# GpSimd zeroes v's heads behind three blocks' powers and the output bias; VectorE takes the first entry norm ahead of the second statistics; TensorE folds ffn1's bias later

**Trace summary.** The page is one execution under the profiler, slowest core; times in us unless marked ns, Lnnn a source line. Parts: engine busy times, 40 slices in busy tenths (PEclk is TensorE's granted clock), DMA queues, the critical chain, the costliest instruction groups (busy, mean ns, idle before and its releaser), DMA issues.

```text
span 156.7 us, 5641 instructions; the slowest of 8 cores (153.3 to 156.7 us)
## 1 busy us (share of the span) xinstructions
PE 145.4 (93%) x2334; PEld 101.5 (65%) x2334; DVE 90.2 (58%) x236; ACT 77.7 (50%) x187; POOL 52.5 (34%) x66
## 2 busy tenths in 40 slices
PE   6919999999689999999999999999999999999990
PEld 2407675967548756567856655654658888999980
DVE  1879089597589560458891525062446947662263
ACT  0301389968741493256878312806375221468930
POOL 8985693203182330330704300170435510020020
PEclk9996599999999999999999999999999999999999
DMA  4899951322001030000000000000012134236001
GB/s 127 181 292 336 330 159 69 73 59 82 4 20 55 4 67 8 0 4 4 6 2 0 4 4 0 0 0 6 0 33 71 67 105 117 88 102 197 4 0 38
DMA packets 5369, 10.66 MB, mean 68 GB/s; under 512 B 856, under 2 KB 1760, under 8 KB 5344
## 3 DMA queue, kind: packets, MB, share of 16 engines
q1 hardware_dynamic: 5040, 9.96, 22.2%
q10 hardware_dynamic: 304, 0.34, 1.0%
HBM read 7.80 MB, written 0.13 MB: 51 GB/s over the span
## 4 chain that ended last, share of the span: by engine, by line
PE 88%; DMA 6%; issue 2%; SPq 1%; DVE 1%; DVEq 0%
PE banks L1160 11%; PE banks L1132 11%; PE banks L1124 10%; PE banks L1001 9%; PE banks L1071 7%; PE banks L1169 6%; PE banks L1092 6%; DMA layer_s<-in_layer_w 6%; PE banks L1018 5%; PE banks L1106 3%; PE banks L1009 3%; PE banks L1177 3%; PE banks L1116 2%; PE banks L992 2%; PE banks L1057 2%
## 5 line engine op out<-in xcount | busy, mean ns | idle before, releaser
L843 DVE TENSOR_TENSOR scores<-banks,decays_s 128x512 f32<-128x512 f32 x27 | 17.0, 684 | 12.5 <-PE banks L1071 12.5
L570 ACT ACTIVATE gelus<-banks,biases 128x512 f32<-128x512 f32 (+1 forms) x20 | 12.6, 644 | 18.5 <-PE banks L1124 18.4
L1160 PE MATMUL banks<-xT,unit_s 128*128 128x256 f32 x80 | 20.0, 383 | 0.0
L539 POOL TENSOR_TENSOR scores<-scores,decays_s 128x512 f32<-128x512 f32 x9 | 11.4, 1272 | 25.5 <-ACT scores L570 25.4
L1132 PE MATMUL banks<-gelus,layer_s 128*128 128x512 f32 (+1 forms) x40 | 19.3, 565 | 0.0
L520 POOL TENSOR_SCALAR var_eps<-square_sums 128x4 f32<-128x4 f32 (+1 forms) x10 | 2.0, 202 | 47.5 <-ACT banks L605 34.1
L1124 PE MATMUL banks<-rows_n,layer_s 128*128 128x512 f32 (+1 forms) x40 | 17.9, 558 | 0.0
L1160 PEld LDWEIGHTS banks<-xT,unit_s 128*128 128x128 f32 x80 | 14.7, 190 | 2.2 <-issue 0.5
L667 ACT ACTIVATE silus<-banks,small 128x256 f32<-128x256 f32 x20 | 9.1, 472 | 13.7 <-PE banks L1160 13.7
L1001 PE MATMUL banks<-rows_n,layer_s 128*128 128x512 f32 (+1 forms) x30 | 15.7, 629 | 0.0
L1071 PE MATMUL banks<-q_heads,kT 32*64 32x128 f32 x576 | 11.7, 279 | 1.9 <-issue 1.9
(11 more groups left out here) (129 smaller groups left out, 255.6 us busy)
## 6 DMA issues: line engine op xcount, KB each, us to landing
unit_s<-in_units SPq DMA_DIRECT2D x10, 384.0 KB, 3.7
layer_s<-in_layer_w SPq DMA_DIRECT2D x2, 576.0 KB, 11.2
res<-in_x SPq DMA_DIRECT2D x4, 256.0 KB, 7.3
q_heads<-qT SPq DMA_DIRECT2D x16, 64.0 KB, 2.2
v_turned<-v_tok SPq DMA_DIRECT2D x8, 128.0 KB, 2.4
layer_s<-in_layer_w SPq DMA_DIRECT2D x2, 256.0 KB, 9.3
small<-in_small SPq DMA_DIRECT2D x1, 508.0 KB, 12.0
decays_s<-in_decays SPq DMA_DIRECT2D x1, 256.0 KB, 7.9
```

The source lines that it names most:

```text
L539: pool.tensor_tensor(mine, mine, over(decays_s[:, QUADS - 1], 2 * SIDES), ALU.mult).then_inc(masked.sem, 1)
L570: return act.activation(to, source, func, **more).then_inc(made.done[made.bank(step, j)], 1)
L843: taken(step, r, dve.tensor_tensor(scores[:, score_slot(step), r], p, over(decays_s[:, r], 2 * SIDES), ALU.mult))
L1160: ins = pe.matmul(to[:, n * OWN:(n + 1) * OWN], unit_s[:, u % UP_RING, a:a + P], xnT, start=True, stop=True)
```

**Timings so far.**

| | us |
|---|---|
| time, median of 2 runs | 157.74 (157.72 to 157.77) |
| the profiled execution's own time | 158.49 |
| its span, slowest core (core 2) | 156.7 |
| spans of the eight cores | 153.3 to 156.7 |
| TensorE busy on core 2 | 145.4 (93%) |
| VectorE busy | 90.2 (58%) |
| ScalarE busy | 77.7 (50%) |
| GpSimd busy | 52.5 (34%) |

**Computes.**

```python
xn = layernorm(x)                        # x: 1 x 2048 x 128, four blocks of 512 tokens in the kernel
x + attn(xn) + moe(xn)

# attn: two layers of multi-head retention (16 heads of 8) and a GELU network, all f32
for i in range(2):
    q, k, v, xo = split((layer_norm(x) * ln1_g + ln1_b) @ proj_w[i] + proj_b[i], 4)
    scores = einsum(q, k) * decay         # lower triangle, decay ** (l - m)
    x = x + ((scores @ v) * silu(xo)) @ reto_w[i] + reto_b[i]
    x = x + gelu((layer_norm(x) * ln2_g + ln2_b) @ ffn1_w[i] + ffn1_b[i]) @ ffn2_w[i] + ffn2_b[i]
# moe: 8 experts of 128 -> 256 -> 128, the best 2 of each token, and 2 shared ones
```

**Patch.** Three lists of steps change; no step itself does. TensorE takes `fold_ffn.0` behind `spread.1.0` instead of behind `spread.0.0`. VectorE takes `norm.0` directly behind `stats.0`, ahead of `cbias` and `stats.1`. GpSimd takes the powers of blocks 0 and 1 ahead of `fill.3`, which zeroes the first columns of the state's tables, and `fill.2`, which zeroes `v_heads` (128 x 4096), behind `tables`, the powers of block 3 and `x_bias`; `q.0.0` and the powers of block 2 follow it.

```diff
--- before.py
+++ after.py
@@ -72,7 +72,7 @@
 
 
 PE = """
-    warm.0 warm.1 cbias/0 warm.2 warm.3 warm.4 spread.0.0/1 fold_ffn.0/2 q.0.0/3 k.0.0/4 v.0.0/5 spread.1.0/6 turn_k.0.0/0
+    warm.0 warm.1 cbias/0 warm.2 warm.3 warm.4 spread.0.0/1 q.0.0/3 k.0.0/4 v.0.0/5 spread.1.0/6 fold_ffn.0/2 turn_k.0.0/0
     x.0.0/1 q.1.0/3 v.1.0/4 spread.3.0/6 x.1.0/5 k.1.0/1 score.0.0.0/0346 q.3.0/5 spread.2.0/1 fold.1/0 kv.0.0/63 pv.0.0.0
     v.3.0/5 q.2.0/4 score.0.0.1/0136 centre.3/5 turn_k.1.0/2 k.3.0/4 centre.0/6 fold_rows.1/0 up.0.1/5 pv.0.0.1
     score.1.0.0/1436 inter.0.0 turn_k.3.0/2 score.1.0.1/5016 k.2.0/4 reto.0.0/3 pv.1.0.0 score.3.0.0/2654 pv.1.0.1
@@ -101,7 +101,7 @@
     turn_r.3.4
 """
 DVE = """
-    stats.0 cbias stats.1 norm.0 stats.3 norm.1 stats.2 v.0.0 norm.3 turn_k.0.0 v.1.0 norm.2 v_turn.0.0 shift.3 score.0.0.0
+    stats.0 norm.0 cbias stats.1 norm.1 stats.3 stats.2 v.0.0 norm.3 turn_k.0.0 v.1.0 norm.2 v_turn.0.0 shift.3 score.0.0.0
     v_turn.1.0 fold.1 kv.0.0 v.3.0 shift.0 fold_ffn.0 centre_w.0 score.0.0.1 turn_k.1.0 shift.2 shift.1 up.0.1 v_turn.3.0
     fold_rows.1 score.1.0.0 turn_k.3.0 gated.0.0 score.1.0.1 reto.0.0 centre_w.1 score.3.0.0 kv.1.0 v.2.0 spread.0.2
     turn_k.2.0 gated.1.0 v_turn.2.0 score.3.0.1 score.2.0.0 reto.1.0 ffn2.0.0.0 kv.2.0 kv.3.0 gate gated.3.0 spread.1.2
@@ -112,7 +112,7 @@
     up.7.1 down.7 ffn2.3.1.0 up.8.1 up.8.0 up.9.1 up.9.0 down.8 down.9 turn_r.3.4
 """
 POOL = """
-    fill.1 fill.0 fill.3 fill.2 var.0 var.1 tables x_bias var.3 q.0.0 var.2 q.1.0 score.0.0.0 score.0.0.1 q.3.0 score.1.0.0
+    fill.1 fill.0 var.0 var.1 fill.3 tables var.3 x_bias fill.2 q.0.0 var.2 q.1.0 score.0.0.0 score.0.0.1 q.3.0 score.1.0.0
     score.1.0.1 score.3.0.0 turn_r.0.2 q.2.0 score.3.0.1 score.2.0.0 turn_r.1.2 turn_r.0.1 kvtok.0.1 turn_r.3.2 score.2.0.1
     turn_r.2.2 turn_r.1.1 kvtok.0.0 kvtok.1.1 turn_r.3.1 kvtok.1.0 kvtok.3.1 q.3.1 kvtok.3.0 turn_r.2.1 kvtok.2.0
     score.3.1.1 kvtok.2.1 turn_r.3.3 turn_r.3.4
```

**Outcome.** The kernel now needs 0.93% more time.

| | before | after |
|---|---|---|
| time, median | 158.19 us (17 runs) | 159.48 us (18 runs) |
| ratio of after to before | | 1.0093, 95% interval 1.006 to 1.0126 |
| spans of the eight cores, profiled execution | 153.3 to 156.7 us | 155.2 to 157.9 us |
| start of the first product of scores and values, mean of eight cores | 28.77 us | 30.15 us |
| from that start to the end of the core, by the same spans | 125.6 to 127.4 us | 125.3 to 127.2 us |

The kernel became 0.9% slower, 1.3 us by the medians, and the forecast was 155.7 us. The mean start of the first product of scores and values moved by 30.15 - 28.77 = 1.38 us, about the same amount. So what the change costs arises ahead of that product, and the work behind it only carries it on. The profiled core after is core 1.

A forecast was written before the change was run, and what follows sets the result against it. TensorE's matmuls, busy for 93% of the span, were taken to bound the kernel. A shift of 1.5 to 2.4 us, called 2.0, gave 157.7 - 2.0 = 155.7 us, range 153.7 to 158.6.

The forecast's parts named there:

- Freeing the first powers: At the kernel's start, without GpSimd's fill: powers start at about 5.8 instead of 8.06, TensorE finishes its first products 5 us earlier.
- The fourth norm gains nothing: On VectorE, behind GpSimd's moved fill (3.51), q's decay (1.3) and a power (1.0): start at 23.9, against 23.87 today.
- The masks then gain 0.9 us: The scores' masks behind the fourth norm come about 0.9 us earlier; first product of scores and values near 27.4 to 27.9.
- the surplus of the early gain: What TensorE gains early, 5 us, beyond the final shift of 1.5 to 2.4 us; it was to turn into short waits.
- The 0.9 us: The masks' gain, from a fourth norm free of GpSimd's multiply that takes about 1.2 instead of 2.06 us.
- The sum itself: First product from 29.32 to 27.4 to 27.9, written as a shift of 1.5 to 2.4 us, called 2.0.
- The strongest way to the other side: Third norm held to about 21.7, TensorE idle some 4 us, low clock costing about 3: about 159.5; no chance of its own.
- From the first product on the shift carries to the end: Behind the first product of scores and values the work is unchanged, packed on TensorE; the 2.0 us shift reaches the end.

**Why the prediction was wrong.**

The main cause is the new place of the fill in GpSimd's list. With GpSimd's list alone put back, and the norm's and the fold's new places kept, the kernel took 156.68 us, 0.988 of the kernel before on the same chip; with the whole change it takes 159.48, 1.0093 of it. The 3.51 us of zeroing used to run from 4.4 to 7.9, at the cost of the first powers. Now they run from about 17.8 to 21.3, between pieces of VectorE's and GpSimd's work that the first scores need. With the zeroing taken out of that place and done by ScalarE, and the rest of the new list kept, the first product of scores and values started at 27.05 on average; with four unused powers (4.0 us) in that place, at 30.46.

Point by point:

- **Freeing the first powers starts TensorE's products about 5 us earlier, at full clock.** This was right. The first spread (TensorE turning the first normed block) starts at 8.08 without a wait (11.65 after a wait of 3.28 us before), q and k start at 9.64 instead of 14.41 (the profiled cores), and in 14 to 16 us the granted clock is 1.00 (2.4 GHz) where it was 0.50 (1.2 GHz).
- **The fourth norm gains nothing: the output bias, the fill, q's decay and a power stand ahead of it, to 23.9.** This was right as well: it starts at 23.4 to 24.1 on all cores (22.2 to 23.9 before).
- **The masks then gain 0.9 us, the first product of scores and values starts at 27.4 to 27.9, and the surplus of the early gain turns into short waits.** This is the step that failed. The product starts at 29.3 to 30.9, 30.15 on average, against 28.77 before. The forecast had counted the moved fill as time on GpSimd alone. On seven of eight cores the third norm, 1.1 us of work, lies beside the output bias and the fill and takes 5.05 to 6.12 us; TensorE waits 3.9 to 5.0 us for it, one long wait and not short ones, and on core 1 the clock is 0.50 in 24 to 26 us. On six of these cores its scores then come so late that the masks start only at 26.6 to 28.1.
- **The 0.9 us was to come from a fourth norm that takes 1.2 instead of 2.06 us.** It does take 1.1 on six cores (2.07 on the other two), but there the copy of v's heads right behind it takes 1.56 instead of 0.58, beside GpSimd's multiply of q's decay, which gives the gain back.
- **The sum itself did not close.** Masks 0.9 us earlier put the product at 28.4, not at 27.4 to 27.9; the other 0.5 to 1.0 had no source. And 27.4 to 27.9 against 29.32 is a shift of 1.4 to 1.9 us, where 1.5 to 2.4 was written and 2.0 taken.
- **The way round the held norm does not help.** On the one core where the norm took 1.11 us the masks began at 27.76 all the same: the powers of block 2 came late, and the fourth norm's successors on VectorE were held by GpSimd's multiplies, one copy to 1.26 us and a shift of 4 columns, 0.16 elsewhere, to 1.11 us. With four unused powers in the place of the fill, which leave the third norm at 1.1 to 1.9 us, the product started at 30.46 on average and the time was 1.023 of before; without them, at 27.05 and 1.002. So the hold of the norm is seen, but it is not needed for the loss. Either path is about as long as the other, and both come from the same 3.5 to 4 us on GpSimd.
- **The strongest way to the other side was named with about 159.5 us: the third norm held, TensorE idle some 4 us around 20, the clock down for about 3 us of loss.** The hold and the wait are what the traces show on seven cores, but the size is not: from the spread to the first scores the low clock takes about 1.6 us, not 3. That the measured 159.48 lies on 159.5 is partly luck, as the forecast reckoned from 157.7 and the kernel before measured 158.19 in all its runs. The case was judged the less likely one, though the same memset held a small VectorE operation for 2.37 us in the trace of before, and a third norm that comes some 4 us earlier than its 20.39 of before falls at the output bias (16.89) with the fill right behind it.
- **From the first product on the shift carries to the end.** This was right: 1.38 us at the product, 1.3 us between the median times.

How much of the loss is the clock: four unused products in TensorE's wait kept the clock at 1.00 there and left the held norm (5.05 us on core 1) and the late powers as they were. From the spread to the first scores TensorE then took 2.28 us on core 2, against 3.87 on core 1 of the changed kernel, and the product started at 28.95 on average of the undisturbed cores, against 30.15. These cores averaged 154.4 us, against 156.2 with the change. Before the change it was 154.2 on the chip of these products and 154.7 in the profiled execution that goes with the 156.2. So nearly all of a loss of 1.5 to 2.0 us at the cores' ends is what the clock takes after the wait. The Trainium skill, "TensorE: Matmul & The Clock Gate", section "What's actually happening", says that the idle array drops to 1.2 GHz; the traces agree, with 0.50 after the waits.

On the hold, the Trainium skill says in "SBUF — State Buffer", section "Who interferes with whom", that GpSimd and a VectorE operation in a mode that takes both its ports lock each other out, and that whoever issues first has the ports for its whole instruction. The held norm agrees with the lock; no run here shows the ports themselves. The length of the lock does not agree. If it ended with each GpSimd instruction, the norm would get in between two of them. Measured, one norm instruction of the changed kernel took 4.33 us beside a sum of 0.73 and the fill of 3.51 right behind it. With the fill split into 16 short memsets (4.12 us in all) one took 4.93 us, and no gain came. Here the measurement decides.

What stays open: whether the held norm alone, with the powers of block 2 in time, would cost as much; no run separated it in that direction. Also why the zeroing by ScalarE, which put the product 1.7 us earlier than before, gave the cores only 0.6 us and the time nothing clear of its interval.

**What to carry to other kernels.**

Before moving a long GpSimd memset or multiply into a gap, look at VectorE's row in the same stretch: a `TENSOR_SCALAR` or copy from SBUF that started beside one in these traces ended with it. In this kernel the fill held a variance operation at 5.6 in its old place, a norm at 7.1 right behind the first powers and a norm at 16.6 in its new place; when ScalarE zeroed instead, from 3.5 to 7.8, the variance operations beside it took 0.17 us and the first norm 1.11. And when the forecast leaves TensorE a surplus, add up whether it will be spent in one wait: one of 4 to 5 us was followed here by low clock that took another 1.6 us.

**What the runs showed of the hardware that was not expected.**

- In the changed kernel a VectorE norm instruction that waited beside GpSimd was not let in between a sum (0.73 us) and the memset behind it (3.51): it took 4.33 us, 0.34 alone.
- Sixteen memsets of 128 x 256 in a row (4.12 us), in the place of that one, hold a waiting VectorE instruction as one of 128 x 4096 (3.51 us) does: the norm beside them took 6.72 us on core 0, one instruction of it 4.93.
- Powers of 4 columns on GpSimd, 1.0 us each, do not do that: in the kernel before the change, the first norm of core 2, from 10.48, took 1.11 us beside powers that ran from 10.66 to 12.67.
- A shift of 4 columns with two SBUF inputs, 0.16 us alone, took 1.11 us beside GpSimd's multiply of the scores.
